# Two attention layers and a mixture of experts: causal mask on GpSimd, a new order of diagonal blocks, a score ring across round ends

### What does this kernel compute?

```python
# layer 1: X (4, 2048, 256), 16 heads of 16
scores = jnp.einsum('bhqk,bhsk->bhqs', q, k) * scale
causal = jnp.tril(jnp.ones((S, S), dtype=bool))
scores = jnp.where(causal, scores, -inf)
attn = jax.nn.softmax(scores, axis=-1)
attn_out = jnp.einsum('bhqs,bhsk->bhqk', attn, v)
x = layernorm(x + jnp.einsum('hdv,bhsv->bsd', o_w, attn_out))
# layer 2
qkv = (x @ W_qkv + b_qkv).reshape(B, S, 3, H, hd)
attn = jax.nn.softmax(jnp.einsum('bqhd,bkhd->bhqk', q, k) / sqrt(hd), axis=-1)
attn_out = jnp.einsum('bhqk,bkhd->bqhd', attn, v).reshape(B, S, D)
gate = jax.nn.softmax(x @ W_gate + b_gate, axis=-1)   # the best 2 of 8 experts are combined
expert_out = jnp.einsum('bsd,edf->bsef', x, W_experts) + b_experts
x = layernorm(x + attn_out + jnp.einsum('bsef,bse->bsf', expert_out, combine))
```

### Which lines change?

The causal mask is no longer a minimum with a mask tile on VectorE but a selection by position on GpSimd. In layer 1 the diagonal blocks of a tile are placed among full blocks of the next tile. The score ring no longer restarts with each round: loops of TensorE and ScalarE hold three rounds, so that the bank of a score follows from its number over all rounds. In both layers TensorE waits once for a quad, for both of its exponentials, and then issues the next two scores and the values; the first step of the next round is issued ahead of the last transposes of a round. The weights of layer 2 are split on VectorE, one piece in each of the first eight rounds, and loaded by SyncE into five buffers.

```diff
 NPR = 8
+TURNS = 3
+RAW = 5
+EARLY = 1
 N_BLOCKS = B * NT
...
     return (r + 1) * per + c
-def before(u, n, ring):
-    if u >= ring:
-        return u - ring + 1
-    last = max(v for v in range(n) if v % ring == u % ring)
-    return last + 1 - n
 def rounds(k, engine, n):
...
     def stage(self, ctx):
-        self.raw = self.k.sb(f"raw{self.layer}", [P, 2, E * D // 2], F32, ctx)
-        self.loaded = [self.k.sem(f"weights_loaded{p}_{self.layer}") for p in range(2)]
+        self.raw = self.k.sb(f"raw{self.layer}", [P, RAW, E * D // 2], F32, ctx)
+        self.loaded = [self.k.sem(f"weights_loaded{p}_{self.layer}") for p in range(RAW)]
     def pieces(self):
...
         src, _, _, _, width = self.pieces()[n]
-        dst = self.raw[:, n % 2, 0:width]
+        if n >= RAW:
+            engine.wait_ge(self.step, 2 * (n - RAW) + 2)
+        dst = self.raw[:, n % RAW, 0:width]
         if len(src.shape) == 3:
             dst = dst.rearrange("p (e n) -> p e n", n=D)
-        engine.dma_start(dst, src).then_inc(self.loaded[n % 2], 16)
-    def prepare(self, pool):
+        engine.dma_start(dst, src).then_inc(self.loaded[n % RAW], 16)
+    def split(self, dve, n):
         nc = self.k.nc
-        for n in range(2):
-            self.load(pool, n)
-        for n, (_, parts, c, at_col, width) in enumerate(self.pieces()):
-            raw = self.raw[:, n % 2, 0:width]
-            high, low = (part[:, c, at_col:at_col + width] for part in parts)
-            pool.wait_ge(self.loaded[n % 2], 16 * (n // 2 + 1))
-            nc.gpsimd.tensor_copy(high, raw).then_inc(self.step, 1)
-            pool.wait_ge(self.step, 2 * n + 1)
-            nc.gpsimd.tensor_tensor(low, raw, high.bitcast(F32), ALU.subtract).then_inc(self.step, 1)
-            pool.wait_ge(self.step, 2 * n + 2)
-            if n + 2 < len(self.pieces()):
-                self.load(pool, n + 2)
+        _, parts, c, at_col, width = self.pieces()[n]
+        high, low = (part[:, c, at_col:at_col + width] for part in parts)
+        raw = self.raw[:, n % RAW, 0:width]
+        dve.wait_ge(self.loaded[n % RAW], 16 * (n // RAW + 1))
+        nc.vector.tensor_copy(high, raw).then_inc(self.step, 1)
+        dve.wait_ge(self.step, 2 * n + 1)
+        nc.vector.tensor_tensor(low, raw, high.bitcast(F32), ALU.subtract).then_inc(self.step, 1)
+        dve.wait_ge(self.step, 2 * n + 2)
 class Projection:
...
     causal = layer == 1
-    quads = [(t, kb) for t in range(NT) for kb in range((t + 1) * SUB if causal else NKB)]
+    def causal_order():
+        below = [[(t, kb) for kb in range(t * SUB)] for t in range(NT)]
+        edge = [[(t, kb) for kb in range(t * SUB, (t + 1) * SUB)] for t in range(NT)]
+        out = [edge[0][0], edge[0][1], below[1][0], below[1][1], edge[0][2], below[1][2], edge[0][3], below[1][3]]
+        for s in range(SUB):
+            out += [edge[1][s], *below[2][2 * s:2 * s + 2]]
+        for s in range(SUB):
+            out += [edge[2][s], *below[3][2 * s:2 * s + 2]]
+        for s in range(SUB):
+            out += [edge[3][s], below[3][2 * SUB + s]]
+        return out
+    quads = causal_order() if causal else [(t, kb) for t in range(NT) for kb in range(NKB)]
     NQ = len(quads)
     NH = 2 * NQ
+    assert TURNS * NH % NSC == 0 and NH % NPR == 0
+    first_quad = [min(n for n, (t, _) in enumerate(quads) if t == u) for u in range(NT)]
     last_quad = [max(n for n, (t, _) in enumerate(quads) if t == u) for u in range(NT)]
+    first_of_chunk = [min(n for n, (_, kb) in enumerate(quads) if kb // SUB == c) for c in range(NT)]
     last_of_chunk = [max(n for n, (_, kb) in enumerate(quads) if kb // SUB == c) for c in range(NT)]
...
         rs = sb("rs", [P, 2, SUB, G], F32)
-        o_n = sb("o_n", [P, 2, SUB, G, DK], F32)
-        mask = sb("mask", [P, P], F32)
         warm = sb("warm", [P, 1], F32)
         warmed = sem("warmed")
-        consts = sem("mask_loaded")
+        mask_due = sem("mask_due")
         ones_set = sem("k_ones_set")
...
             normed = sem("out_normed")
+            o_n = sb("o_n", [P, 2, SUB, G, DK], F32)
             stored = sem("out_stored")
...
             def _(sp):
-                if causal:
-                    sp.dma_start(mask[:, :], k.a["mask"]).then_inc(consts, 16)
                 for s in q_loaded:
...
                     load_q(sp, 0, t)
-                with rounds(k, mybir.EngineType.SP, R - 1) as last:
+                def load_round(last):
                     r = last + 1
...
                         load_q(sp, r, t)
-            if weights:
+                done = 0
+                if weights:
+                    for n in range(RAW):
+                        weights.load(sp, n)
+                    done = len(weights.pieces()) - RAW
+                    with rounds(k, mybir.EngineType.SP, done) as last:
+                        load_round(last)
+                    for n in range(RAW, len(weights.pieces())):
+                        weights.load(sp, n)
+                with rounds(k, mybir.EngineType.SP, R - 1 - done) as i:
+                    load_round(i + done)
+            if causal:
                 @block.gpsimd
                 def _(pool):
-                    weights.prepare(pool)
-                    pool.wait_ge(weights.step, 2 * len(weights.pieces()))
+                    pool.sem_inc(masked, 2 * NKB)
+                    with rounds(k, mybir.EngineType.Pool, R) as r:
+                        for n, (t, kb) in enumerate(quads):
+                            for half in range(2 if kb >= SUB * t else 0):
+                                u = 2 * n + half
+                                pool.wait_ge(probs_ready, at(r, NH, u + 1))
+                                pool.sem_inc(mask_due, 1)
+                                part = prob[:, u % NPR, :, off(t, kb):off(t, kb) + P]
+                                nc.gpsimd.affine_select(part, part, [[0, 2], [1, P]], ALU.is_ge, 0.0, base=0,
+                                                        channel_multiplier=-1).then_inc(masked, 1)
             if layer == 2:
...
                 pe.wait_ge(ones_set, 2)
-                def scores(r, u):
+                def scores(r, turn, u):
                     n, half = u // 2, u % 2
...
                     w0 = off(t, kb)
-                    if kb == 0 and half == 0:
+                    if n == first_quad[t] and half == 0:
                         pe.wait_ge(q_loaded[t], at(r, 16 * NQD, 16 * NQD))
-                    if t == (kb // SUB if causal else 0) and kb % SUB == 0 and half == 0:
+                    if n == first_of_chunk[kb // SUB] and half == 0:
                         pe.wait_ge(kv_loaded[kb // SUB], at(r, 16 * NKD, 16 * NKD))
-                    pe.wait_ge(probs_ready, at(r, NH, before(u, NH, NSC)))
+                    sc = 2 * ((turn * NH + u) % NSC)
                     for e in range(2):
                         rows = slice(e * PAIR, e * PAIR + ROWS + 1)
-                        last = nc.tensor.matmul(ps[:, 2 * (u % NSC) + e, w0:QT], kst[rows, half, kb * P:(kb + 1) * P],
+                        last = nc.tensor.matmul(ps[:, sc + e, w0:QT], kst[rows, half, kb * P:(kb + 1) * P],
                                                 qst[rows, half, t * QT + w0:(t + 1) * QT], start=True, stop=True)
...
                     w0 = off(t, kb)
-                    if kb == 0:
+                    if n == first_quad[t]:
                         pe.wait_ge(o_read, at(r, OSTEPS * NT, OSTEPS * (t - 1)))
-                    pe.wait_ge(probs_ready, at(r, NH, 2 * n + 2))
                     if causal and kb >= SUB * t:
...
                                                 prob[:, (2 * n + j // 2) % NPR, j % 2, w0:QT],
-                                                start=kb == 0, stop=n == last_quad[t])
+                                                start=n == first_quad[t], stop=n == last_quad[t])
                     last.then_inc(pv_done, 1)
-                def turn(r, t):
+                def o_turn(r, t):
                     pe.wait_ge(o_copied, at(r, NT, t + 1))
...
                     last.then_inc(o_turned, 1)
-                def ahead(r, u, final):
+                def ahead(r, turn, u, final):
                     if u < NH:
-                        scores(r, u)
+                        scores(r, turn, u)
                     elif not final:
-                        scores(r + 1, u - NH)
-                def round_of(r, final):
-                    for n in range(NQ):
-                        ahead(r, 2 * n + NSC, final)
-                        if n + 1 < NQ:
-                            ahead(r, 2 * n + NSC + 1, final)
-                        values(r, n)
-                        t, kb = quads[n]
-                        if t and kb == 1:
-                            turn(r, t - 1)
-                    ahead(r, NH + NSC - 1, final)
-                    turn(r, NT - 1)
+                        scores(r + 1, (turn + 1) % TURNS, u - NH)
```

(90 more changed lines are left out.)

### Where does the old version spend its time?

The page is one execution under the profiler, slowest core; times in us unless marked ns, Lnnn a source line. Parts: engine busy times, 40 slices in busy tenths (PEclk is TensorE's granted clock), DMA queues, the critical chain, the costliest instruction groups (busy, mean ns, idle before and its releaser), DMA issues. The chain is left out here.

```text
span 4026.8 us, 74015 instructions
## 1 busy us (share of the span) xinstructions
PE 3772.8 (94%) x24512; PEld 1526.9 (38%) x24512; DVE 1100.5 (27%) x2838; ACT 3169.9 (79%) x3771; POOL 151.8 (4%) x172
## 2 busy tenths in 40 slices
PE   6649999999999979999989999999999999999998
PEld 5532223233323357878762222222222222222222
DVE  3333222222222258887870000100011000100001
ACT  3338999899998922222219999999999999999998
POOL 2211000000000000000000000000000000000000
PEclk9868999999999989999999999999999999999999
DMA  6663121212212123222221111110011111111110
GB/s 178 203 178 76 47 61 45 62 45 57 55 53 59 30 56 90 71 90 73 82 70 38 31 37 39 49 37 23 25 45 44 37 33 29 41 34 37 33 34 22
DMA packets 255206, 236.58 MB, mean 59 GB/s; under 512 B 156808, under 2 KB 165392, under 8 KB 254928
## 3 DMA queue, kind: packets, MB, share of 16 engines
q1 hardware_dynamic: 251920, 223.49, 21.0%
q0 software_dynamic: 3136, 11.54, 0.9%
HBM read 140.56 MB, written 94.37 MB: 58 GB/s over the span
## 5 line engine op out<-in xcount | busy, mean ns | idle before, releaser
L885 ACT ACTIVATE prob<-ps 128x1024 f32<-128x1024 f32 (+3 forms) x3328 | 2915.2, 1139 | 124.1 <-PE ps L815 119.0
L829 PE MATMUL ps<-prob,v_keys 128*17 128x512 f32 (+2 forms) x13312 | 1700.0, 583 | 32.0 <-DVE prob L904 26.6
L815 PE MATMUL ps<-q_stack,k_stack 49*128 49x512 f32 (+3 forms) x6656 | 1413.9, 473 | 64.6 <-DMA q_stack<-minus_shift 30.7
L815 PEld LDWEIGHTS ps<-q_stack,k_stack 49*128 49x128 f32 x6656 | 597.4, 186 | 1627.1 <-ACT prob L885 1515.5
L948 DVE COPY o_sb<-ps 128x512 f32<-128x512 f32 x128 | 88.5, 692 | 1592.6 <-PE ps L829 1592.6
L829 PEld LDWEIGHTS ps<-prob,v_keys 128*17 128x17 f32 x13312 | 221.7, 95 | 470.0 <-issue 392.3
L904 DVE TENSOR_TENSOR prob<-prob,mask 128x256 f32<-128x256 f32 x512 | 215.0, 441 | 544.8 <-ACT prob L885 539.9
L1371 DVE SCALAR_TENSOR_TENSOR x<-ps,comb,x 128x256 f32<-128x256 f32 x464 | 223.6, 482 | 32.6 <-PE ps L95 12.2
L95 PE MATMUL ps<-we_high,x1t_high 128*128 128x512 f32 x512 | 207.8, 406 | 7.9 <-DVE x L1371 7.9
L95 PE MATMUL ps<-we_low,x1t_high 128*128 128x512 f32 x512 | 202.3, 395 | 0.0
L1228 ACT ACTIVATE x1t_high<-ps 128x512 fp32r<-128x512 f32 x32 | 17.4, 595 | 214.7 <-PE ps L1115 214.7
(11 more groups left out here) (124 smaller groups left out, 2030.1 us busy)
## 6 DMA issues: line engine op xcount, KB each, us to landing
q_parts<-part SPq DMA_DIRECT2D x128, 256.0 KB
k_parts<-part SPq DMA_DIRECT2D x128, 256.0 KB
k_stack<-k_parts SPq DMA_DIRECT2D x256, 128.0 KB, 2.8
q_stack<-q_parts SPq DMA_DIRECT2D x256, 128.0 KB
v_ones<-v SPq DMA_DIRECT2D x128, 136.0 KB, 4.9
v_keys<-v_ones SPq DMA_DIRECT2D x128, 136.0 KB, 2.9
k_stack<-k_parts SPq DMA_DIRECT2D x256, 64.0 KB, 2.6
q_stack<-q_parts SPq DMA_DIRECT2D x256, 64.0 KB
```

Of the source, the lines that this page charges most:

```text
L815: last = nc.tensor.matmul(ps[:, 2 * (u % NSC) + e, w0:QT], kst[rows, half, kb * P:(kb + 1) * P], qst[rows, half, t * QT + w0:(t + 1) * QT] ...
L829: last = nc.tensor.matmul(ps[32 * j:32 * j + VW, 6 + t % 2, w0:QT], vt[:, kb, j, :], prob[:, (2 * n + j // 2) % NPR, j % 2, w0:QT], start= ...
L885: nc.scalar.activation(prob[:, u % NPR, :, w0:QT], ps[:, sc:sc + 2, w0:QT], ACT.Exp, scale=SCALE).then_inc(probs_ready, 1)
```

### What were the times without the change?

| what | us |
| --- | --- |
| time, median of 3 runs (lowest, highest) | 4015.76 (4010.97, 4019.33) |
| the profiled execution: its own time, its span | 4028.52, 4026.8 |
| busy in the span: PE, ACT, DVE, POOL | 3772.8, 3169.9, 1100.5, 151.8 |
| stretch 360 to 1400 (layer 1 attention): ACT busy, of 1040 | 962.0 |
| stretch 2350 to 4026 (layer 2 attention): ACT busy, PE busy, of 1676 | 1648.0, 1646.9 |
| layer 1, a round: from one copy of the first tile's sums to the next | 69.1, 71.3 |

### What was expected?

ScalarE's exponentials were taken to set the pace in both attentions. From 4016 us the forecast took 48 (layer 1), 12 (layer 2) and 5 (weight split and loads), giving 3951 us, range 3895 to 4015.

### Faster or slower?

The edit hardly moved the run time (-0.4%).

The changed kernel took 4000.43 us (median of 5 runs, 3997.9 to 4003.18), the kernel before, run again beside it, 4016.28 us. The ratio is 0.996, 95% interval 0.995 to 0.9971: faster by 16 us, a quarter of the 65 us forecast.

The account below looks back on a forecast made before the run.

Parts of the forecast that it names:

- VectorE's masks at the round's start hold TensorE, its clock falls, ScalarE stands idle: Layer 1, round's start: TensorE waits 1.46 us for masks, its next matmuls run slow, ScalarE stands 2.69 us without scores.
- Of 5 us idle in a round of layer 1, 3 us are won, 48 us in all: Layer 1: of 5 us ScalarE idle per round, 3 us counted as won, 16 x 3 = 48 us.
- some of it back: Layer 1, narrow blocks: short exponentials between scores issued only after both exponentials of a pair cost part of the gain.
- Layer 2: 24 us at most from round ends, half given back beside the transposes, 12 us: Layer 2, round ends: 16 x 1.5 = 24 us at most; later score issue beside transposes returns perhaps half; 12 us counted.
- Weight split and loads: 5 us: Weight split moves from GpSimd to an idle VectorE, and its loads stop competing with the first round's: 5 us.
- GpSimd's selection takes 0.4 to 0.9 us and hides behind two score blocks: GpSimd's mask selection, estimated from its cast and subtraction, hides behind two score blocks TensorE runs before the values.
- The strongest case for a slower kernel: Selection takes 2 us, TensorE waits about 1 us more at 16 x 16 diagonal blocks, clock falls: near 4270 us; slower 0.13.

### Why was the prediction right in direction and wrong in size?

Nearly all of the measured gain has one source: the masks left VectorE. With the masks moved to GpSimd, and of the rest only GpSimd's weight split spread over eight rounds, the kernel before took 3972.1 us in place of 4017.7, 45.6 us less. The rest of the change together gives 28 us of that back (3972.1 to 4000.4 us), mainly through two steps in layer 1: the new order of blocks, and the one wait of TensorE for both exponentials of a quad (a tile of 512 queries with a block of 128 keys) ahead of the next scores. From first to last exponential layer 1 took 1104.5 us with both, 1079.0 with a wait for each score, 1082.8 with the old order, 1072.2 with neither. In 940 us of it TensorE stood 88.0 us ahead of scores with both, 29.7 us with a wait for each score, and 5.9 us with the masks alone moved.

- *VectorE's masks at the round's start hold TensorE, its clock falls, ScalarE stands idle.* Right. With the masks moved alone, rounds of 69.1 to 71.4 us, which were 12 of the 14 after the first, fell to 66.45 us, and the granted clock over layer 1 rose from 0.96 to 1.00. In before, the two rounds without a fall of the clock took 67.6 and 67.7 us: of the 3.3 us that a round lost to masks on VectorE, the lower clock was the larger part.
- *Of 5 us idle in a round of layer 1, 3 us are won, 48 us in all; narrow blocks between full ones and scores issued only after both exponentials cost "some of it back".* This step failed: a round fell by 1.0 us (69.7 to 68.7) and layer 1 by 20 us, and the term that was too large is the gain. The step takes the whole idle time as won and 2 us as given back. The masks alone won 3.3 us a round (69.7 to 66.45), not 5. Counted by the pace of back-to-back exponentials a round lost 6.7 us before, 5.0 of it at the round's start and 1.7 beside the narrow blocks of the other tiles; with the masks alone moved it still lost 1.4 and 2.1 us at these places. The cost was about 2.2 us a round, close to the 2 us: 1.5 us of it vanish with a wait for each score, 1.7 us with the old order, the two overlapping by about 1 us. Over the layer the gain was 57 us, 8.4 of it in the first round, and the cost 37; some 10 us of the 57 may belong to the profiled execution of before, which was slower than its timed ones. I had folded both into one net figure, without working out the gain by what a round would still lose, or the cost at one narrow block, where the rows already showed scores, values and exponentials of each width. The ring of scores across round ends and the early first step show no gain in layer 1: with them, the old order and a wait for each score the usual round took 66.4 us, as long as with the masks alone.
- *Layer 2: 24 us at most from round ends, half given back beside the transposes, 12 us.* The mechanism held inside the layer: a round fell by 1.34 us with a wait for each score (118.67 to 117.33) and by 0.62 us with the single wait (118.05), so that the later issue of scores gave back about half. What the sum did not have are the layer's ends. The 14 rounds between won 8.7 us, the first and the last took back 6.1, and the layer gained 2.6 us. In the last round ScalarE stands 2.31 us with no releaser shown:

```profile
3914.57 3.01 ACT L922 ACTIVATE prob<-ps 128x1024 f32<-128x1024 f32 x3
...
3919.89 3.81 ACT L922 ACTIVATE prob<-ps 128x1024 f32<-128x1024 f32 x4 [2.31 <-issue]
```

This is 55 us into that round, which has code of its own behind the loops of three rounds. Before the same exponential, its 58th, ScalarE stood 1.6 to 2.3 us in all four kernels with such loops, and not at all in the two without, the kernel before and the one with the masks alone moved. Why it stands there is open.

- *Weight split and loads: 5 us.* Not found at the start, where the first exponential came 0.7 us earlier, in a spread of 289 to 297 us over the changed kernel and its four variants. The first round of layer 1 did fall by 7.1 us (78.65 to 71.56), but the trace shows another reason in it than the loads: in before, VectorE's masks met GpSimd's split there. Eight masks of the second tile took 10.49 us in place of 8 times 0.42, and TensorE's values waited 5.2 us for them, 2.83 us at one place:

```profile
314.22 10.49 DVE L904 TENSOR_TENSOR prob<-prob,mask 128x256 f32<-128x256 f32 x8 [1.39 <-ACT prob L885]
...
317.69 2.40 POOL L210 TENSOR_TENSOR we_low<-raw,we_high 128x1024 fp32r<-128x1024 f32 x1
...
320.43 0.97 PE L829 MATMUL ps<-prob,v_keys 128*17 128x384 f32 x8 [2.83 <-DVE prob L904]
```

With the masks on GpSimd and the split still there, but one piece a round, the first round took 70.25 us; no run moved the split alone, so what each of the two won stays open. Against this, the rounds of layer 1 with a split on VectorE behind them took up to 0.46 us more (69.03 beside 68.57), four of them.

- *GpSimd's selection takes 0.4 to 0.9 us and hides behind two score blocks.* Right: 0.416 us, and TensorE's values stood idle 3.5 us for it in 940 us of layer 1. The strongest case for a slower kernel, a selection of 2 us, did not come about.

Left open: with the old order and a wait for each score put back the kernel is still 9 us slower than with the masks alone (3981.2 and 3972.1 us, both with GpSimd's masks). In its trace TensorE stalls where its loop of three rounds begins anew: four such rounds of layer 2 took 20.7 us more in all than the others, and one of layer 1 4.2 us; without these 24.8 us the kernel would stand near 3956 us, an estimate. No run held the rest of the change and left the three-round loops out.

### What carries over to other kernels?

Price a gain and its price apart, each at the place where it falls: a net figure per round of layer 1 hid a gain of 3.3 us and a loss of 2.2. When a producer and a consumer hand short and long pieces to each other, one wait for a pair costs little while the pieces are equal (0.72 us in a layer 2 round of 118 us) and more where short pieces stand among long ones (1.5 us in a layer 1 round of 67 us); there the next piece of work should be issued as soon as the first of the pair is done. When several steps are put into one change, run the step that touches the named wait alone, since here it was worth almost three times the whole.

### What did the runs show of the hardware?

One selection beside VectorE's split of a weight piece took three times its usual length, timeline after:

```profile
746.83 1.22 DVE L207 TENSOR_TENSOR we_low<-raw,we_high 128x1024 fp32r<-128x1024 f32 x1
...
746.95 1.37 POOL L808 TENSOR_SCALAR_AFFINE_SELECT prob<-prob 128x256 f32<-128x256 f32 x1 [0.70 <-ACT prob L922]
...
748.37 1.05 PE L859 MATMUL ps<-prob,v_keys 128*17 128x512 f32 x8 [0.78 <-POOL prob L808]
```

The selection took 1.37 us in place of 0.41, begun 0.12 us into VectorE's subtraction, and TensorE's values waited 0.78 us for it. Six of 512 selections took 0.99 or 1.37 us; with the split on GpSimd, in the kernel with the masks alone moved, none was over 0.41 us. The Trainium skill, "SBUF — State Buffer", section "SBUF: two separate sides", says that a VectorE operation with two SBUF inputs and a GpSimd one that reads SBUF share a port pair, of which the first to start keeps the other out for its whole length; the trace agrees: the selection, begun second, ended 0.27 us after the subtraction. The other way round it shows in the first round of the kernel before: seven of VectorE's 512 masks, each reading two tiles in SBUF, took 0.92 to 2.57 us in place of 0.42, and each of the seven ended 0.28 or 0.29 us after a cast or a subtraction of GpSimd that it ran beside.

In layer 2, with a wait for each score, TensorE's loop of three rounds stalled 2.9 to 3.5 us each time it began anew, and with the single wait it did not: there all rounds but the first and last took 118.05 us. The Trainium skill, "Runtime: NRT & Kernel Launch", section "Instruction fetch mechanics", says that a taken branch to a place outside the instruction window stalls until it is fetched; the stall with no releaser would fit, but no run here shows why the single wait is free of it.
